# Cross attentions: scores as three products of halves, with q as weights and masked copies of k moving

## What was changed

The scores of four heads that lie next to each other become one `product` of halves: q (64 partitions, 128 columns) is the weights and is split into fp32r halves once, and k is moved, 512 columns at a time, from four copies, each with the dimensions of one head of four kept and scaled by 1/4. The high halves of these copies are made on ScalarE and the low halves on VectorE. The heads of a step are now neighbours, so that the scaling of a sequence's heads is one instruction and not two. The copy of the gathered heads (GATHER) is made one step earlier, behind the copy of the turned probabilities instead of ahead of it, and what follows it is one step earlier too. The core of the diff:

```diff
-    TURN, USE, GATHER, BACK, SCALE, HEADS_TURN, PROJECT, ADD = 2, 3, 7, 8, 9, 10, 11, 13
+    TURN, USE, GATHER, BACK, SCALE, HEADS_TURN, PROJECT, ADD = 2, 3, 6, 7, 8, 9, 10, 12
...
         xnt = (sb("xnt_hi", [P, KT, UT], F32R), sb("xnt_lo", [P, KT, UT], F32R))
         cnt = (sb("cnt_hi", [P, KT, UT], F32R), sb("cnt_lo", [P, KT, UT], F32R))
-        q_all = sb("q_all", [P, KT, UT])
-
-        q = [[sb(f"q{i}_{h}", [P, KT, UT]) for h in range(SIDES)] for i in range(2)]
-        k_t = [sb(f"k{i}", [P, KT, UT]) for i in range(2)]
+        q = [(sb(f"q_hi{i}", [P, KT, UT], F32R), sb(f"q_lo{i}", [P, KT, UT], F32R)) for i in range(2)]
+        k_all = sb("k_all", [P, KT, UT])
+
+        k_t = [(sb(f"k_hi{i}", [P, KT * UB, 4, SEQ], F32R), sb(f"k_lo{i}", [P, KT * UB, 4, SEQ], F32R))
+               for i in range(2)]
         v = sb("v", [P, 2, UB, HEADS, VW])
         shifted = sb("shifted", [P, ROWS, 4, SEQ])
         top = sb("top", [P, ROWS, 4])
...
                     if there:
 
-                        r, cols = c % ROWS, slice(c // ROWS % UB * SEQ, (c // ROWS % UB + 1) * SEQ)
-                        i = c // US % 2
+                        r, b = c % ROWS, c // ROWS % UB
+                        i, m, half = c // US % 2, r // 2, slice(r % 2 * (P // 2), (r % 2 + 1) * (P // 2))
                         pe.wait_ge(taken, n + 1)
                         if c % US == 0:
-                            pe.wait_ge(s["k_taken"], t + 1)
-                        if c % US < ROWS:
-                            pe.wait_ge(s["q_even"], ROWS * t + r + 1)
-                            pe.wait_ge(s["q_odd"], ROWS * t + r + 1)
-                        for m in range(KT):
-                            for o in range(2):
-                                j = 2 * m + o
-                                last = nc.tensor.matmul(ps_s[c % 2][:, j * SEQ:(j + 1) * SEQ],
-                                                        q[i][2 * r + o][:, m, cols], k_t[i][:, m, cols],
-                                                        start=True, stop=True)
-                        last.then_inc(s["scores_ready"], 1)
+                            pe.wait_ge(s["q_low"], t + 1)
+                            pe.wait_ge(s["k_high"], 4 * t + 4)
+                            pe.wait_ge(s["k_low"], 4 * t + 4)
+                        product(nc, ps_s[c % 2][:], [a[half, m, b * SEQ:(b + 1) * SEQ] for a in q[i]],
+                                [a[half, m * UB + b, :, :].rearrange("p s t -> p (s t)") for a in k_t[i]],
+                                True, True).then_inc(s["scores_ready"], 1)
                     n, _, _, there = at(k, c, TURN)
                     if there:
 
...
-                            head = SIDES * (j // 2) + 2 * r + j % 2
+                            head = ROWS * r + j
...
-                        for m in range(KT):
-                            last = nc.scalar.activation(k_t[i][:, m, :], ps_f[0][:, m * UT:(m + 1) * UT], ACT.Identity,
-                                                        bias=b_k[:, m:m + 1])
-                        last.then_inc(s["k_taken"], 1)
+                def keys(t, first=False):
+                    ac.wait_ge(s["k_ready"], t + 1)
+                    if not first:
+                        ac.wait_ge(s["k_low"], 4 * t)
+                    for m in range(KT):
+                        last = nc.scalar.activation(k_all[:, m, :], ps_f[0][:, m * UT:(m + 1) * UT], ACT.Identity,
+                                                    bias=b_k[:, m:m + 1])
+                    last.then_inc(s["k_taken"], 1)
+
+                def keys_even(t, i):
+                    ac.wait_ge(s["k_taken"], t + 1)
+                    for h in range(4):
+                        nc.scalar.activation(k_t[i][0][:, :, h, :], k_all[:].rearrange("p k (b t) -> p (k b) t", t=SEQ),
+                                             ACT.Copy, scale=side[:, h:h + 1]).then_inc(s["k_high"], 1)
+
+                def take_q(t, i):
                     ac.wait_ge(s["q_ready"], t + 1)
                     for m in range(KT):
-                        last = nc.scalar.activation(q_all[:, m, :], ps_f[1][:, m * UT:(m + 1) * UT], ACT.Identity,
-                                                    bias=b_scaled[:, m:m + 1], scale=HD ** -0.5)
-                    last.then_inc(s["q_scaled"], 1)
-
-                def even_heads(t, i, pairs):
-                    ac.wait_ge(s["q_scaled"], t + 1)
-                    for r in pairs:
-                        nc.scalar.activation(q[i][2 * r][:], q_all[:], ACT.Copy,
-                                             scale=side[:, 2 * r:2 * r + 1]).then_inc(s["q_even"], 1)
+                        last = nc.scalar.activation(q[i][0][:, m, :], ps_f[1][:, m * UT:(m + 1) * UT], ACT.Identity,
+                                                    bias=b_q[:, m:m + 1])
+                    last.then_inc(s["q_high"], 1)
 
                 def front(t):
                     turned_high(t)
-                    take(t, 0)
-                    even_heads(t, 0, range(ROWS))
+                    if not masked:
+                        keys(t, True)
+                    take_q(t, 0)
+                    keys_even(t, 0)
 
                 def step(k, c):
+                    n, _, _, there = at(k, c, TURN)
+                    if there:
+
+                        ac.wait_ge(s["probs_turned"], ROWS + n + 1)
+                        ac.wait_ge(s["heads_ready"], n + 1)
+                        nc.scalar.activation(probs_t[:, c % 2, :], ps_t[:],
+                                             ACT.Copy).then_inc(s["probs_copied"], 1)
                     if ends(c, GATHER):
                         b = at(k, c, GATHER)[2]
                         ac.wait_ge(s["heads_ready"], 2 + ROWS * b + ROWS)
                         ac.wait_ge(s["heads_back"], b + 1)
                         nc.scalar.activation(heads_t[:].rearrange("p r t -> p (r t)"), ps_o[:],
                                              ACT.Copy).then_inc(s["heads_copied"], 1)
-                    n, _, _, there = at(k, c, TURN)
-                    if there:
-
-                        ac.wait_ge(s["probs_turned"], ROWS + n + 1)
-                        ac.wait_ge(s["heads_ready"], n + 1)
-                        nc.scalar.activation(probs_t[:, c % 2, :], ps_t[:],
-                                             ACT.Copy).then_inc(s["probs_copied"], 1)
...
                     if ahead(c, 3):
                         turned_high(t + 1)
                     if ahead(c, 5):
-                        take(t + 1, (c // US + 1) % 2)
-                    for half in range(2):
-                        if ahead(c, 6 + half):
-                            even_heads(t + 1, (c // US + 1) % 2, (2 * half, 2 * half + 1))
+                        if not masked:
+                            keys(t + 1)
+                        take_q(t + 1, (c // US + 1) % 2)
+                    if ahead(c, 6):
+                        keys_even(t + 1, (c // US + 1) % 2)
 
                 run(ac, front, step)
 
...
                                                               op1=ALU.mult)
                     last.then_inc(s["k_taken"], 1)
 
-                def odd_heads(t, i, pairs):
-                    dve.wait_ge(s["q_scaled"], t + 1)
-                    for r in pairs:
-                        nc.vector.tensor_scalar(q[i][2 * r + 1][:], q_all[:], side[:, 2 * r + 1:2 * r + 2], None,
-                                                ALU.mult).then_inc(s["q_odd"], 1)
+                def query_low(t, i):
+                    dve.wait_ge(s["q_high"], t + 1)
+                    for m in range(KT):
+                        last = nc.vector.scalar_tensor_tensor(
+                            out=q[i][1][:, m, :], in0=ps_f[1][:, m * UT:(m + 1) * UT], scalar=b_q[:, m:m + 1],
+                            in1=q[i][0][:, m, :].bitcast(F32), op0=ALU.add, op1=ALU.subtract)
+                    last.then_inc(s["q_low"], 1)
+
+                def keys_low(t, i, sides):
+                    for h in sides:
+                        dve.wait_ge(s["k_high"], 4 * t + h + 1)
+                        nc.vector.scalar_tensor_tensor(
+                            out=k_t[i][1][:, :, h, :], in0=k_all[:].rearrange("p k (b t) -> p (k b) t", t=SEQ),
+                            scalar=side[:, h:h + 1], in1=k_t[i][0][:, :, h, :].bitcast(F32), op0=ALU.mult,
+                            op1=ALU.subtract).then_inc(s["k_low"], 1)
...
                         heads = ps_h[:].rearrange("p (r j d) -> p r j d", j=ROWS, d=VW)
                         link(nc.vector.reciprocal(inv_sum[:], heads[:, :, :, HD]))
-                        for m in range(KT):
-                            last = nc.vector.tensor_tensor(
-                                mixed[:, m * P:(m + 1) * P].rearrange("p (r o d) -> p r o d", o=2, d=HD),
-                                heads[:, :, 2 * m:2 * m + 2, 0:HD],
```

(51 more changed lines are left out.)

## The program it belongs to

```python
q = split_heads(x @ Wq.T + bq)          # 16 heads of 16 dimensions
k = split_heads(context @ Wk.T + bk)
v = split_heads(context @ Wv.T + bv)
scores = einsum('bhqd,bhkd->bhqk', q, k) / sqrt(16)
# second attention only:
scores = where(padding_mask, -1e9, scores) + causal_mask
out = einsum('bhqk,bhkd->bhqd', softmax(scores), v)
x = x + out.reshape(B, S, 256) @ Wo.T + bo
```

## The kernel as it stood

| what | before |
|---|---|
| median of 3 runs | 2202.71 us (2199.92 to 2202.73) |
| profiled execution: its time, and its span | 2201.66 us, 2199.8 us |
| mean granted clock of TensorE | 0.887 |
| first and last score matmul, first attention | from 645.9 us; last reading of the scores at 834.2 us |
| first and last masking of scores, second attention | 1547.8 us, 1751.3 us |
| one q copy on ScalarE (shortest, median) | 701, 708 ns |
| one q copy on VectorE (shortest, median, longest) | 473, 479, 1266 ns |
| busy share of the span: TensorE, VectorE, ScalarE, GpSimd | 76%, 71%, 58%, 37% |

### Profiler output for the unedited kernel

The page is one execution under the profiler, slowest core; times in us unless marked ns, Lnnn a source line. Parts: engine busy times, 40 slices in busy tenths (PEclk is TensorE's granted clock), DMA queues, the critical chain, the costliest instruction groups (busy, mean ns, idle before and its releaser), DMA issues. The chain is left out here.

```text
span 2199.8 us, 34289 instructions
## 1 busy us (share of the span) xinstructions
PE 1681.7 (76%) x12397; PEld 1496.6 (68%) x12397; DVE 1566.5 (71%) x2410; ACT 1269.9 (58%) x2420; POOL 808.8 (37%) x427
## 2 busy tenths in 40 slices
PE   5465748655669996989999988996888835999980
PEld 2355546455567775989999976775777725999970
DVE  3998989989957775447767565664877664677656
ACT  4576766856536664447888633332555515888860
POOL 2988887898710000240000153442333343000005
PEclk8786878776789998999999998997999967999995
DMA  5001000000010002035666329001000016666623
GB/s 180 29 30 39 30 29 29 30 29 29 20 39 11 10 6 85 25 103 197 213 223 217 114 87 319 0 0 40 11 11 10 1 60 239 221 211 208 221 92 107
DMA packets 91810, 195.70 MB, mean 89 GB/s; under 512 B 16848, under 2 KB 66640, under 8 KB 80016
## 3 DMA queue, kind: packets, MB, share of 16 engines
q1 hardware_dynamic: 73952, 165.86, 22.7%
q0 software_dynamic: 6144, 16.79, 2.4%
q10 hardware_dynamic: 11568, 11.14, 1.5%
HBM read 150.37 MB, written 43.38 MB: 88 GB/s over the span
## 5 line engine op out<-in xcount | busy, mean ns | idle before, releaser
L87 PE MATMUL e_u<-e_xnt_lo,e_w_hi 128*128 128x256 f32 (+1 forms) x800 | 255.6, 319 | 33.1 <-DVE e_w_lo L2209 14.6
L384 PE MATMUL m_ps_t<-ident,m_h 128*128 128x128 f32 x512 | 102.4, 366 | 214.5 <-DVE m_h L686 184.4
L88 PE MATMUL e_a<-e_w_hi,e_hid_lo 128*128 128x256 f32 x928 | 263.1, 283 | 0.0
L87 PE MATMUL e_a<-e_w_lo,e_hid_hi 128*128 128x256 f32 x928 | 263.0, 283 | 0.0
L89 PE MATMUL e_a<-e_w_hi,e_hid_hi 128*128 128x256 f32 x928 | 262.9, 283 | 0.0
L88 PE MATMUL e_u<-e_xnt_hi,e_w_lo 128*128 128x256 f32 (+1 forms) x800 | 242.6, 303 | 0.0
L89 PE MATMUL e_u<-e_xnt_hi,e_w_hi 128*128 128x256 f32 (+1 forms) x800 | 242.0, 302 | 0.0
L384 PEld LDWEIGHTS m_ps_t<-ident,m_h 128*128 128x128 f32 x512 | 81.7, 189 | 228.3 <-DVE m_h L686 197.1
L1759 DVE TENSOR_TENSOR e_hid_lo<-e_hid,e_hid_hi 128x256 fp32r<-128x256 f32 (+1 forms) x216 | 108.8, 504 | 173.8 <-ACT e_hid_hi L1575 171.6
L671 DVE RECIPROCAL m_quot<-m_quot 128x512 f32<-128x512 f32 x64 | 212.8, 3331 | 27.6 <-POOL m_quot L266 27.3
L1568 ACT ACTIVATE e_hid<-e_u,e_b 128x256 f32<-128x256 f32 (+1 forms) x216 | 116.0, 537 | 139.2 <-PE e_u L89 137.1
(11 more groups left out here) (391 smaller groups left out, 4755.8 us busy)
## 6 DMA issues: line engine op xcount, KB each, us to landing
e_raw<-in_e_W SPq DMA_DIRECT2D x90, 1024.0 KB, 4.8
m_b_all<-m_rows SPq DMA_DIRECT2D x32, 512.0 KB, 3.7
regions<-zeros SPq DMA_DIRECT2D x1, 16384.0 KB, 53.4
sorted_out<-e_block_out ACTq DMA_DIRECT2D x42, 256.0 KB, 2.2
e_block_in<-regions SPq DMA_DIRECT2D x23, 256.0 KB, 3.2
e_b<-in_e_b SPq DMA_DIRECT2D x45, 128.0 KB, 5.0
sorted_in<-zeros SPq DMA_DIRECT2D x1, 4864.0 KB, 18.3
e_block_in<-sorted_in SPq DMA_DIRECT2D x19, 256.0 KB, 5.4
```

Of the source, the lines that this page charges most:

```text
L87: nc.tensor.matmul(out, lh, rl, start=first, stop=False, skip_group_check=skip)
L88: nc.tensor.matmul(out, ll, rh, start=False, stop=False, skip_group_check=skip)
L384: last = nc.tensor.transpose(ps_t[:, b // 2, left:left + P], h[:, at, k, c, b * P:(b + 1) * P], ident[:])
```

## A guess before measuring

TensorE was taken to set the pace in both attentions, VectorE close behind. Gains of 23, 12 and 3 us less 13 for stalls and 3 for longer starts made 22 us off 2202.7, so 2181 us, range 2158 to 2200.

## Timing with the edit

Slower: a run takes 6.8% more time than it did.

| | before | after |
|---|---|---|
| median of six runs | 2201.3 us | 2354.4 us (2335.4 to 2359.7) |
| ratio | | 1.0678, 95% interval 1.0646 to 1.071 |
| profiled execution: time, span | 2201.7, 2199.8 us | 2346.7, 2344.9 us |
| mean granted clock of TensorE | 0.887 | 0.835 |
| first to last subtraction of maxima, first attention | 186 us | 258 us |

The change makes the kernel 153 us slower, 7%. In the profiled executions both attentions together are 145 us longer (72 + 73), as much as the spans differ; the stages between them keep their times within 2 us.

The account below looks back on a forecast made before the run.

Parts of the forecast that it names:

- Three of 512 take at most 0.72 us, 0.18 us a step less, 23 us: TensorE's scores, both attentions: three 512-column products replace eight records of 0.9 us in all, saving 23 us over 128 steps.
- VectorE's low copies are made behind the step before: 0.8 us of stall a unit.: First step of a unit needs all four low copies of k; 0.8 us stall in each of 16 units, 13 us.
- strongest way to a slower kernel: Bunched VectorE and ScalarE work delays each unit's first score over 3 us, ending near 2215 us; chance of slower 0.12.
- VectorE's busy time: Both attentions: with the added subtractions VectorE reaches some 85 to 90% of a shorter unit.
- The earlier copy of the gathered heads gives 12 and 3 us: Copy one step earlier, ahead of the exponential, cuts TensorE's wait: 12 us credited in the second attention, 3 in the first.

## Afterwards

### Why the prediction was wrong

The prediction was 2181 us, 22 us faster; measured was 2354.4, 153 us slower.

**The main cause, which the prediction didn't have at all: the score products contract 64 partitions ("rows" of TensorE) and not 128.** With the same instructions, columns and waits, but 128 partitions, the changed kernel took 2245.2 us in place of 2354.4. That is 109 of the 153 us. It has two parts.

- The clock. It had no term in the prediction's sum, which left it at its level of before without a reason. In the two attentions it was granted at 0.74 and 0.73 with 64 rows, at 0.96 and 0.89 with 128 (1.00 and 0.97 in the kernel before). After a 3.4 us wait TensorE was busy in 17.79 of the next 18 us and stayed at 1.2 GHz; with 128 rows, after a wait of 4.1 us, it was back at 2.4 GHz after some 4 us.
- The pace. At the upper clock the three 64-row products of a step take 0.90 us up to the next matmul. Those of 128 rows take 0.80 us in a step that stands behind the same matmuls (the product with v), and 0.70 us behind a product of halves. That is 0.1 to 0.2 us a step, 13 to 26 us in 128 steps.

So the clock has some 80 to 95 of the 109 us; this split is an estimate worked out from these rows and was not run by itself. It agrees with the clock's own figures: 0.74 of 259 us and 0.73 of 277 us make 284 us at the lower level, against 68 us with 128 rows (0.96 of 206, 0.89 of 234). The difference of 216 us at half the clock is worth at most 108.

TensorE's timeline shows where the pace goes, with 64 rows after the change and then with 128 rows:

```profile
699.33 0.50 PE L87 MATMUL x_s<-x_k_lo,x_q_hi 64*128 64x512 f32 x1
699.67 0.39 PE L88 MATMUL x_s<-x_k_hi,x_q_lo 64*128 64x512 f32 x1
699.91 0.39 PE L89 MATMUL x_s<-x_k_hi,x_q_hi 64*128 64x512 f32 x1
700.23 0.65 PE L978 MATMUL x_t<-ident,x_shifted 128*128 128x128 f32 x4
```

```profile
703.47 0.50 PE L87 MATMUL x_s<-x_k_lo,x_q_hi 128*128 128x512 f32 x1
703.80 0.40 PE L88 MATMUL x_s<-x_k_hi,x_q_lo 128*128 128x512 f32 x1
704.04 0.39 PE L89 MATMUL x_s<-x_k_hi,x_q_hi 128*128 128x512 f32 x1
704.27 0.60 PE L978 MATMUL x_t<-ident,x_shifted 128*128 128x128 f32 x4
```

From the second product to the third it is 0.24 us with either number of rows. From the third to the next matmul, which has 128 rows, it is 0.32 us with 64 rows and 0.23 with 128. Behind a product of halves (128 rows) the first product also differs, 0.34 us against 0.23. So the extra time stands where the number of rows changes, and not in the products.

**"Three of 512 take at most 0.72 us, 0.18 us a step less, 23 us"** is the step that failed first. The price came from rows with 128 partitions, and for 128 it is near: 0.70 to 0.80 us. With 64 it is 0.90, and the eight fp32 records that were taken out had 0.89 in most steps and 1.00 in some. The gain was next to nothing. The Trainium skill, in "TensorE: Matmul & The Clock Gate" (Why this matters for your kernels), says that a single matmul of 32 rows takes as long as one of 128. The middle product agrees (0.24 us with 64 rows and with 128), but a step with its changes of rows took 0.1 to 0.2 us more.

**"VectorE's low copies are made behind the step before: 0.8 us of stall a unit."** The place was right and the size wrong: TensorE's waits for the low copies came to 34.6 us in 16 units, not 13, up to 3.4 us in the first attention and 5.3 in the second. The prediction gave such a wait as its strongest way to a slower kernel, ending near 2215 us. Taking it away, by letting the scores of every unit read the first unit's copies of k, was worth 36 us with 64 rows (2354.4 to 2318.8) but only 6 us with 128 (2245.2 to 2239.6). With 128 rows most of the time went into other waits instead; with 64 the clock behind the wait cost as well (0.74 and 0.73 with the wait, 0.77 and 0.74 without).

**Left out: where VectorE's new work stands in its order.** The prediction gave VectorE's busy time, but that isn't what cost. The low half of q was put at the end of step 5, where VectorE has to wait for the projection and then for ScalarE's high half, 17.1 us in 170 us, while the scores of the step after wait for it. In the kernel with 128 rows and no wait for k, moving it one step later brought the time from 2239.6 to 2208.1 us: 32 us, some of it by way of the clock.

**"The earlier copy of the gathered heads gives 12 and 3 us"** held as far as it was tried. With the old places the kernel with 128 rows and no wait for k took 2258.0 us in place of 2239.6, so it gives 18 us there, of which the clock has a part (0.90 and 0.89 with the old places, 0.95 and 0.93 with the new).

The sum, one edit after the other: 2354.4, by 128 rows 2245.2, by no wait for k 2239.6, by the low half of q later 2208.1; 9 us are left to the time before. These steps depend on their order, as the wait for k shows. What the last 9 us are wasn't tried; the longer start of the first attention (the first subtraction comes 3 us later) and VectorE's added subtractions are candidates.

What moves the clock is settled only in part. In the kernel before, cut to 64 rows, it was 1.00 from 660 to 840 us, with TensorE busy in 169.70 of 180 us, but after some gaps it fell and stayed low for 6 and 19 us. With 128 rows it also fell after some gaps, and was back after 4 to 8 us, with a wait of 4.1 us ahead of one fall. With 64 rows after the change stretches of 17 to 40 us were common, and short gaps came before one fall, 0.27 and 0.68 us. So in the attentions the stretches of over 8 us at the lower level stood only where 64-row products and gaps came together. Whether the number of rows as such counts, or the cells in use, or the data in them, no run here tells apart.

### What to carry to other kernels

Price a matmul that uses half of TensorE's partitions from a row that has half of them, in its pace and in its clock; trading partitions for fewer instructions gave nothing here. When the clock of a stage is at the upper level in the profile before, it is part of what a change can lose: here it was lost where the products had half the rows and TensorE had new gaps. And when work is added to an engine that runs in order, ask at the place where it is put what its inputs wait for; here a wait of up to 2.5 us there delayed the scores behind it, on an engine busy 74% of the time.

### What the runs showed of the hardware

- TensorE busy in 17.79 of 18 us was held at a clock of 0.50, in steps with 64-row score products; the same program with 128 rows was back at 1.00 after some 4 us.
- Eight fp32 records of 64 rows in place of 128, with nothing else changed, took 1.08 us and not 0.89 to the next matmul in most steps, at a clock of 1.00. The kernel was 36 us slower (2235.9 us), some 22 of them by this.
- Three products of 512 columns with 64 rows took 0.34, 0.24 and 0.32 us to the next one's start, the last of these to a matmul with 128 rows; with 128 rows behind a product of halves all three took 0.23 to 0.24 us.
- VectorE's subtraction for a low copy of k, both operands in SBUF, took 746 ns on average in the first attention after the change. In the second attention, where GpSimd subtracts at the same time, it took 942 ns in the run with 128 rows and no wait for k. The prediction took 0.68 us from a subtraction whose one operand was in PSUM.
